# Attention steps spread over two of three layers of the preceding feed-forward block

**Trace summary.** The page is one execution under the profiler, slowest core; times in us unless marked ns, Lnnn a source line. Parts: engine busy times, 40 slices in busy tenths (PEclk is TensorE's granted clock), DMA queues, the critical chain, the costliest instruction groups (busy, mean ns, idle before and its releaser), DMA issues.

```text
span 3174.7 us, 68153 instructions; the slowest of 8 cores (3122.6 to 3174.7 us)
## 1 busy us (share of the span) xinstructions
PE 2940.8 (93%) x25218; PEld 2082.0 (66%) x25218; DVE 1305.2 (41%) x3080; ACT 1219.9 (38%) x1223; POOL 703.3 (22%) x460
## 2 busy tenths in 40 slices
PE   4778877878999998999999999999999999999999
PEld 1434443337788884468888854488878854788885
DVE  3444434785433334533333344423323345433334
ACT  2234432323444432445555515466656612111110
POOL 2789988999500000000000000000000000000000
PEclk8989988999999999999999999999999999999999
DMA  9888769567877785346655563355555553455555
GB/s 253 202 186 216 197 154 227 177 174 222 203 165 159 155 182 185 94 131 161 160 156 159 161 203 113 97 155 155 155 148 155 138 183 113 121 151 149 153 152 178
DMA packets 331775, 523.69 MB, mean 165 GB/s; under 512 B 31552, under 2 KB 142400, under 8 KB 331456
## 3 DMA queue, kind: packets, MB, share of 16 engines
q1 hardware_dynamic: 310720, 443.83, 53.1%
q0 software_dynamic: 20736, 75.51, 8.2%
HBM read 443.59 MB, written 75.63 MB: 164 GB/s over the span
## 4 chain that ended last, share of the span: by engine, by line
PE 83%; DVE 6%; DMA 5%; issue 2%; SPq 2%; ACT 2%; DVEq 0%; ACTq 0%
PE pf L1470 49%; PE pf L1489 12%; PE pf L1526 6%; PE psc L1397 5%; PE pav L1370 4%; PE pf L1451 3%; PE pf L1456 3%; DMA q_sp<-kst 3%; DVE opnd L1715 2%; DMA ring<-yc 1%; SPq L1174 1%; DVE opnd L1718 1%; PE pt L1418 1%; ACT kst L1929 1%; PE pn L1428 0%
## 5 line engine op out<-in xcount | busy, mean ns | idle before, releaser
L1470 PE MATMUL pf<-opnd,ring 128*128 128x256 bf16 x14336 | 1613.7, 274 | 16.6 <-DVE u L1784 14.3
L1470 PEld LDWEIGHTS pf<-opnd,ring 128*128 128x128 fp8e4 x14336 | 1384.8, 98 | 264.5 <-issue 101.1
L1880 ACT ACTIVATE ptb<-psc,mb 128x2048 bf16<-128x2048 f32 x192 | 377.7, 1967 | 310.4 <-PE psc L1397 309.3
L1489 PE MATMUL pf<-xn_fm,ring 128*128 128x512 bf16 x2048 | 462.3, 384 | 31.8 <-DVE th L1746 22.4
L1489 PEld LDWEIGHTS pf<-xn_fm,ring 128*128 128x128 fp8e4 x2048 | 195.8, 98 | 290.0 <-issue 69.0
L1885 ACT ACTIVATE ptb<-psc,mb 128x1024 bf16<-128x1024 f32 (+3 forms) x256 | 192.6, 790 | 256.7 <-PE psc L1397 255.5
L1370 PE MATMUL pav<-vb,ptb 128*128 128x65 bf16 x4352 | 192.7, 194 | 39.0 <-DVE xs L1633 32.8
L1370 PEld LDWEIGHTS pav<-vb,ptb 128*128 128x128 bf16 x4352 | 178.3, 98 | 72.5 <-issue 52.5
L1526 PE MATMUL pf<-ring,opnd 128*128 128x512 fp8e4 x896 | 202.8, 388 | 20.0 <-DMA ring<-yc 20.0
L1456 PE MATMUL pf<-xn_fm,wqk_bf 128*128 128x256 bf16 (+1 forms) x1024 | 211.4, 356 | 1.1 <-DVE xn_fm L1572 1.1
L1958 ACT ACTIVATE opnd<-cc,c_sh 128x512 bf16<-128x512 f32 x128 | 92.4, 722 | 294.3 <-DVE cc L1788 293.2
(11 more groups left out here) (84 smaller groups left out, 2127.2 us busy)
## 6 DMA issues: line engine op xcount, KB each, us to landing
ring<-hc SPq DMA_DIRECT2D x512, 256.0 KB, 3.8
ring<-hq SPq DMA_DIRECT2D x384, 256.0 KB, 3.7
qin<-hq POOLq DMA_DIRECT2D x64, 512.0 KB, 6.8
hc<-qsum POOLq DMA_DIRECT2D x64, 512.0 KB, 4.1
ring<-w SPq DMA_DIRECT2D x128, 256.0 KB, 2.8
xbuf<-x_kv SPq DMA_DIRECT2D x32, 512.0 KB, 8.8
ring<-yc SPq DMA_DIRECT2D x64, 256.0 KB, 4.8
ring<-yq SPq DMA_DIRECT2D x48, 256.0 KB, 3.6
```

The lines of the kernel that those rows point to most:

```text
L1470: ins = g.matmul(pf[n % 3][:, 0:256], ring[r % NS][:, k * 128:(k + 1) * 128], opnd[:, slot(m, k), :], start=(k == 0), stop=(k == 15))
L1489: ins = g.matmul(pf[n % 3][:], ring[r % NS][:, (j * 8 + ic) * 128:(j * 8 + ic + 1) * 128], xn_fm0[:, ic, :], start=(ic == 0), stop=(ic == 7))
L1880: g.activation(buf[:], psc[:], AF.Exp, scale=0.125, bias=bias).then_inc(s_exp, 1)
```

**Timings so far.**

| what | value |
|---|---|
| time, median of 2 runs (range) | 3224.67 us (3182.36 to 3266.99) |
| profiled execution: its own time, and the span of its slowest core | 3176.22 us, 3174.7 us |
| TensorE, VectorE, ScalarE, GpSimd busy | 93%, 41%, 38%, 22% |
| granted TensorE clock, mean of the cores | 0.973 to 0.982 of full |
| exponential of a step, 128x2048 (ScalarE, L1880) | 1967 ns |
| ScalarE table load | 1283 ns |
| a mask operation (VectorE, L1616), two per masked step | 285 ns |
| gated layer's products | L1489 |
| wide layers' products | L1470 |

**Task.**

```python
x = x + attention(layernorm(x))            # causal, softmax(q k^T / 8) v
n = layernorm(x)
h = silu(n @ w1.T * s1) * (n @ w2.T * s2)  # the gated layer, 1024 -> 4096, twice
h = gelu(h @ h1.T * sh1)                   # wide layer, 4096 -> 4096
h = gelu(h @ h2.T * sh2)                   # wide layer, 4096 -> 4096
x = x + h @ w3.T * s3                      # 4096 -> 1024
```

**Change tried.** The slots that attention steps of groups 1 to 3 aim at are computed anew. Before, a group's steps were spread over the first 286 of the block's 302 slots, at odd slots only within the gated layer. Now they are spread over slots 58 to 286: the 64 slots of the gated layer are left out but for the last few. The number of steps and their contents are the same, and masks, evictions, loads and stores follow their steps' slots by the same rules as before. Group 0, which stands beside the projections, is not touched.

```diff
@@ -1115,10 +1115,7 @@
             if g_ == 0:
                 want = 54 + i * 108 // n
             else:
-                want = (i + 1) * 286 // (n + 1)
-                if want < G_W12 and want % 2 == 0:
-                    want += 1
-                want = max(want, 5) + GA + (g_ - 1) * G_BLK
+                want = G_W12 - 6 + (i + 1) * 228 // (n + 1) + GA + (g_ - 1) * G_BLK
             at = max(want, at + 1)
             STEP_SLOT.append(at)
```

**Effect.** The kernel now needs 2.0% more time.

| | kernel before | changed kernel |
|---|---|---|
| median time | 3182.85 us (10 runs) | 3246.17 us (13 runs) |
| lowest to highest | 3161.49 to 3506.36 us | 3216.64 to 3654.28 us |
| ratio to before | 1 | 1.0199, 95% interval 1.0158 to 1.0239 |
| span of the slowest core in the profiled execution | 3174.7 us | 3242.4 us |

The medians contain executions in which the cores of one die ran at a lower clock; the ratio leaves them out. By the ratio the kernel became 2.0% slower, with an interval from 1.6% to 2.4%: it is slower beyond doubt, but whether by more than 2% stays open. The median lies above the predicted range.

The account below looks back on a forecast made before the run. The prediction took TensorE to bound the kernel in every feed-forward block. From 3176 us, 39 us lost and 10 gained gave about 3205, put at 3198 us because VectorE may be ahead of the estimate; range 3155 to 3238.

Parts of the forecast that it names:

- The side: Whole kernel: slower, 3198 us from 3176; chances: faster by over 2% 0.03, within 2% 0.86, slower by over 2% 0.11.
- 5 us counted as won in the first block: First block's gated layer: 31 us idle, but VectorE keeps setting the pace when attention leaves, so 5 us won, not 31.
- TensorE's clock, which was put at nothing: Third block: no clock loss in the sum; clock appeared only in the 3140 us case, first block back from 0.94.
- the price of the mask stops: Third block: VectorE evicts, then masks (2 x 285 ns); about 1.3 us of waiting, 16 times, 20 us lost.
- 7 us taken off at the end: Whole kernel: about 3205 us put at 3198, since VectorE may often be ahead of the estimate.
- Attention costs its own TensorE time wherever it stands: Every feed-forward block: TensorE bounds, steps cost 1.04 to 1.10 us each; moving them pays only where TensorE idled.
- The waits in the third block: Third block with denser steps: 20 us for masks, 8 us for head outputs, 9 us for scores.
- 8 for head outputs: Third block, steps in the very next slot: four of 16 heads wait about 2 us for their predecessor's output.
- 9 for scores: Third block: some nine scores wait about 1 us each for an exponential delayed by a table load.
- The count of masks in the slot of their value sums: Third block: half of the 32 masked steps have mask and value sums in one slot, 16 times.
- The 5 us of idle time that the gated layer was to give back: Third block's gated layer: the move by itself gives about 5 us, as TensorE was busy 138.67 of 144.00 us.
- The sum: Whole kernel: 39 us lost, 10 gained, from 3176 us: about 3205, then put at 3198.

**Why the prediction was wrong.**

The forecast was 3198 us, 22 above the 3176 it started from, with a range up to 3238. Measured was 3246.17 us and a ratio of 1.0199 (1.0158 to 1.0239), which is some 63 us. The side was right, the size a third of what it should have been. The steps that failed are, by size: 5 us counted as won in the first block, where 10.7 were lost; TensorE's clock, which was put at nothing and cost about 10; the price of the mask stops, 20 us for what rose by 29.0; and 7 us taken off at the end without a row that bears on them.

**The main cause.** In the third block, which carries the densest attention (130 steps, 1.74 slots apart instead of 2.18), a mask now often falls due in the same slot as the value sums that need it. VectorE first evicts the product of the slot before, then masks, and TensorE stands meanwhile. TensorE's wait for masks in that block's wide layers was 30.9 us in 23 stops, where it had been 1.9 in 4. The block's gated and wide layers took 700.6 us instead of 651.9, which is 48.7 of the 59 us that the stages lost. With the masks put one slot earlier and nothing else altered, the wide layers there fell from 587.7 to 552.0 us and the ratio from 1.0199 to 1.0068. That takes back 35.7 of the 48.7 us; the other 13.0 stay with the density, as waits for exponentials (13.4 us in all) and head outputs (7.6). With the old spacing and all masks as late as their value sums, blocks two and three lost 112 us. So most of the cost is the due slot, and the density by itself is the smaller part. The prediction had this mechanism, with too low a price.

**Attention costs its own TensorE time wherever it stands: right.** In the second block the gated layer lost 22.8 us and the wide layers gained 22.4. Only in the gated layer of the first block was it nearly free: TensorE waited for VectorE there anyway.

**The waits in the third block, forecast as 20 us for masks, 8 for head outputs, 9 for scores: the kinds right, the masks' price wrong.** In the wide layers the waits for masks rose from 1.9 to 30.9 us, for head outputs from 0 to 7.2 (four stops, as forecast) and for scores from 3.4 to 9.0: 41.8 us for 37. The count of masks in the slot of their value sums was right, 17 where 16 had been put, but they cost 28.9 us, 1.7 each and not 1.3. Ten stood behind one eviction, about 1.1 us each. For the other seven the slot before also held the four operations with which VectorE builds operand sums, and these cost 2.1 or 2.9 us each; the forecast had left them out. The 5 us of idle time that the gated layer was to give back came (5.3 us to 0), so TensorE's idle time in the block rose by 37.1 us, for 32 by the forecast.

**The clock: a term that was missing.** I priced stops only by their own length. TensorE's granted clock fell beside them: 23.9 us at 1.2 GHz instead of 2.4 in these wide layers, 3.4 before, which costs about 10 us. It is seen in windows of the changed kernel around two such falls (stretch, length, busy us, clock, DMA share, GB/s):

```profile
2304.00:2318.00 14.00, 11.92 (x140) 9.60 (x138) 4.54 (x15) 8.83 (x9) 0.00 (x0) 1.00 0.66 152
2318.00:2321.40 3.40, 3.40 (x18) 2.01 (x19) 0.00 (x0) 1.97 (x1) 0.00 (x0) 0.54 0.27 72
2325.00:2339.00 14.00, 11.27 (x125) 9.36 (x126) 3.01 (x9) 8.10 (x7) 0.00 (x0) 0.99 0.51 152
2339.00:2346.00 7.00, 5.87 (x41) 3.81 (x39) 0.73 (x2) 3.77 (x2) 0.00 (x0) 0.53 0.14 37
2346.00:2356.00 10.00, 10.00 (x116) 8.53 (x114) 2.53 (x8) 5.04 (x7) 0.00 (x0) 1.00 0.43 113
```

TensorE was busy 11.92 and 11.27 of 14 us before the clock fell, and no stop in this stage was over 2.92 us. The second of these falls came behind a stop of 2.73 us for an exponential, not for a mask. With the masks moved, the half clock fell to 10.2 us; with late masks at the old spacing it rose to 20.5 and 18.8 us in blocks two and three. The Trainium skill, "TensorE: Matmul & The Clock Gate", section "What's actually happening", says that the gate follows how busy the array has been of late; these runs agree: the time at half clock rose from 3.4 to 23.9 us where the idle time rose from 5.7 to 48.1.

**The first block, 5 us won: wrong, with the wrong sign.** I saw that VectorE paces that gated layer, as a group of its operand sums takes 2949 ns on average instead of 293 while GpSimd computes weight sums. But I did not follow it to the end: if VectorE holds the layer's length, the attention that leaves frees nothing, and all of it is added to the wide layers. Measured: 1.1 us out of the gated layer, 11.8 us into the wide ones, 10.7 us lost; 11.9 us with this part of the change alone. With GpSimd's sums left out, the gated layer did give its share (127.4 to 113.1 us) and the block was neutral. The Trainium skill, "SBUF — State Buffer", section "Who interferes with whom", states that a VectorE instruction with two inputs in SBUF contends with a GpSimd instruction that reads SBUF. The traces agree for two of the four groups of such instructions: 3298 and 2087 ns beside GpSimd's operations, 292 and 284 without them. The other two groups, at 278 and 292 ns, did not pay.

**The sum.** Stated before rounding was a loss of 29 us; I then took 7 off because VectorE might be ahead of my estimate. It was not: it was behind, by an eviction or by more. From 29 the rest is: first block 15.7 us, clock 10.2, waits in the third block 5.1, a part of that block that no term explains 1.4, less 2.4 in the second block. That makes 59.0.

**What to carry to other kernels.**

When steps of one pipeline are put closer together, recompute every helper that is placed at a fixed distance behind its producer: what stood a slot ahead of its consumer can land in the consumer's slot, behind other work on the same engine. Price each such meeting by all that stands ahead of the helper: here 1.1 us behind one eviction, 2.1 to 2.9 where four more operations came first. Work moved out of a stage that another engine paces was hardly a gain there (1.1 us of 14) and had to be charged in full where it arrived (11.8 us). Where TensorE makes many stops of a microsecond, price the lost clock as well, here about 10 us on 37 of idle time.

**What the runs showed of the hardware that was not expected.**

- Stops of at most 2.9 us, 48.1 us in 587.7, went with 23.9 us at half clock; with 22.0 us in 552.0 it was still 10.2 us, and with 5.7 in 505.3 it was 3.4.
- GpSimd's fp8 operations take about 2 us each, and a VectorE operation on two operands in SBUF that meets them took 3298 ns on average, longer than one of them. Of the four operations that build operand sums the first and the third, L1712 and L1715, paid (49.5 and 31.3 us in the first gated layer); the second and the fourth, L1713 and L1717, took 278 and 292 ns. The trace shows which operations pay:

```profile
603.33 2.02 POOL L1339 TENSOR_TENSOR qsum<-qin 128x1024 fp8e4<-128x1024 fp8e4 x1
603.54 3.92 DVE L1712 TENSOR_TENSOR opnd<-opnd 128x256 bf16<-128x256 bf16 x1
...
605.29 2.01 POOL L1341 TENSOR_TENSOR qsum<-qsum,qin 128x1024 fp8e4<-128x1024 fp8e4 x1
...
607.38 0.28 DVE L1713 TENSOR_TENSOR opnd<-opnd 128x256 bf16<-128x256 bf16 x1
607.45 2.08 POOL L1343 TENSOR_TENSOR qsum<-qin,qsum 128x1024 fp8e4<-128x1024 fp8e4 x1
607.59 2.09 DVE L1715 TENSOR_TENSOR opnd<-opnd 128x256 bf16<-128x256 bf16 x1
...
609.78 0.29 DVE L1717 TENSOR_TENSOR opnd<-opnd 128x256 bf16<-128x256 bf16 x1
```

L1712 begins under one GpSimd operation and stays through the next, which follows without a gap. It ends at 607.46, 0.16 us after the end of that operation, behind which GpSimd pauses until 607.45. L1713 starts in this pause and is spared; L1715 falls under the next operation and lasts until that one is over; L1717 runs in the pause behind it. It is so throughout: on this core the 32 operations of L1712 and L1715 up to 740 us all end 0.15 to 0.16 us after the end of a GpSimd operation with a pause behind it, and 15 of them have stayed through a place where two follow without one. So the VectorE operation did not get in between two GpSimd operations, but waited for the first pause. Whether a pause after each would help was not tried.
